# First convolution ahead of the first transposes, the router's exponentials ahead of the gelus, and four steps of the second group and the loop reordered

## The edit

Only the order of the instructions changes, apart from three additional warm-up products (two passes each on TensorE) between the first transposes; the warm-up's target also goes from `y_ps` to `ob_ps`. In the opening, convolution 0 goes ahead of the first transposes, `pairs(0, 0)` ahead of two diagonals, and the additions of the diagonal are spread over the steps. In the second group, the exponentials go ahead of the gelus, and convolutions 2 to 4 and the steps of VectorE move. In the loop, `norm1` of the next group goes behind `weigh(n, 2)`.

```diff
 inputs_T(n, first)                      # TensorE
                 for b in range(GB):
+                    if first and b:
+                        warm(1)
 opening, TensorE
+                convolve(0, 0, True)
                 pe.wait_ge(consts, 1)
-                inputs_T(0)
-                for s in range(6):
+                inputs_T(0, True)
+                for s in range(1, 6):
                     convolve(0, s, True)
...
+                convolve(1, 2)
                 normed_T(0)
-                convolve(1, 2)
+                convolve(1, 3)
                 pe.wait_ge(high_ok, PARTS)
-                pe.wait_ge(low_ok, 1)
+                pe.wait_ge(low_ok, 2)
                 logits(0, range(GB))
                 pe.wait_ge(wl_ok, 2 * CHUNKS)
                 up(0, 0)
                 up(0, 1)
-                convolve(1, 3)
+                convolve(1, 4)
                 up(0, 2)
+                combine_T(0)
                 up(0, 3)
-                combine_T(0)
                 pe.wait_ge(pick_ok, 1)
                 spread(0, 0)
                 spread(0, 1)
-                convolve(1, 4)
                 convolve(1, 5)
-                pe.wait_ge(low_ok, 2)
 opening, ScalarE
-                act.wait_ge(consts, 2)
-                nc.scalar.copy(pickr[:], pick[:]).then_inc(pick_ok, 1)
                 norm1(0)
                 inputs(0, 0)
                 inputs(0, 1)
                 norm1(1)
+                act.wait_ge(consts, 2)
+                nc.scalar.copy(pickr[:], pick[:]).then_inc(pick_ok, 1)
...
                 normed(0)
+                router(0)
                 gelu(0, 0)
                 gelu(0, 1)
-                router(0)
                 gelu(0, 2)
+                combine(0)
                 gelu(0, 3)
-                combine(0)
 opening, VectorE
                 norm1(1)
-                add_diagonal(1)
-                add_diagonal(2)
                 attend(0, 0)
-                add_diagonal(3)
-                for s in range(1, 6):
+                for s in range(1, len(toep_in)):
+                    add_diagonal(s)
                     attend(0, s)
+                attend(0, 4)
+                attend(0, 5)
...
                 attend(1, 1)
+                attend(1, 2)
+                weight_low(b2r[QR:2 * QR], b2_sb[QR:2 * QR], b2r[QR:2 * QR], 4)
                 lows(0)
-                attend(1, 2)
+                attend(1, 3)
                 router_max(0)
                 router_top(0)
                 router_combine(0)
-                attend(1, 3)
                 attend(1, 4)
                 weigh(0, 0, first=True)
-                weight_low(b2r[QR:2 * QR], b2_sb[QR:2 * QR], b2r[QR:2 * QR], 4)
                 attend(1, 5)
                 weigh(0, 1)
 loop, VectorE
-                if nxt:
-                    norm1(t + 1)
                 attend(t, 6)
                 weigh(n, 2)
+                if nxt:
+                    norm1(t + 1)
                 weigh(n, 3)
 opening, GpSimd
                 diagonal(0)
-                pick_rows(1)
+                pairs(0, 0)
                 diagonal(1)
                 diagonal(2)
                 rstd_1(0)
-                pairs(0, 0)
                 pairs(0, 1)
+                pick_rows(1)
                 diagonal(3)
 loop, GpSimd
                 if nxt:
-                    rstd_1(t + 1)
                     pairs(t + 1, 0)
                 low(n, 0)
+                folds(t, 5)
+                if nxt:
+                    rstd_1(t + 1)
                 low(n, 1)
-                folds(t, 5)
                 folds(t, 6)
```

More of the change, by code:

```diff
@@ L280, in product, with inputs_T @@
                 return nc.tensor.matmul(o, al, bh, start=False, stop=stop)
-            def inputs_T(n):
+            def inputs_T(n, first=False):
                 after(pe, cT_ok, n - 1)
                 for b in range(GB):
+                    if first and b:
+                        warm(1)
                     pe.wait_ge(xn_ok, n * GB + b + 1)
@@ L396, in logits, with warm @@
                     m.then_inc(logit_ps, 1)
[L398 to L402, removed]
+            def warm(n):
+                for _ in range(n):
+                    nc.tensor.matmul(ob_ps[1][:, 0:P], ones[:], ones[:], start=True, stop=True)
             def weight_low(w, j):
@@ L515, in last_group @@
                 down(n, range(2, E), True)
-            warm()
+            pe.wait_ge(fill_ok, 1)
+            warm(WARM)
             opening()
@@ L897, in iteration @@
                 n = t - 1
+                attend(t, 6)
+                weigh(n, 2)
                 if nxt:
                     norm1(t + 1)
-                attend(t, 6)
-                weigh(n, 2)
                 weigh(n, 3)
```

## What the kernel has to compute

```python
def xattn(k, v, q, ssm_kernel, D, head_dim):      # k = v = ctx, q = layernorm(x), 16 heads of 8 rows
    kv = einsum('bhil,bhjl->bijhl', k_, v_)
    y = irfft(rfft(kv, 512) * rfft(ssm_kernel, 512), 512)[..., :256]
    return einsum('bijhl,bhil->bjhl', y + kv * D, q_)
def ffn(x):                                       # x = layernorm(x), 8 experts, top 2
    raw = softmax(x @ w_gate); topk_w, idx = top_k(raw, 2)
    combine = sum(one_hot(idx) * softmax(topk_w))
    for e in range(8):
        out += combine[:, e:e+1] * (gelu(x @ W1[e] + b1[e]) @ W2[e] + b2[e])
x = x + xattn(ctx, ctx, layernorm(x), ssm_kernel, D, 8)
x = x + ffn(layernorm(x))
```

## Baseline

| | us |
|---|---|
| time, median of 3 runs (lowest to highest) | 222.19 (221.72 to 223.13) |
| the profiled execution's own time | 222.79 |
| its span in the profile | 221.1 |
| busy TensorE / VectorE / GpSimd / ScalarE | 198.7 / 174.1 / 114.7 / 93.8 |
| TensorE busy, 0 to 46.9 us | 40.18 |
| 46.9 to 65.75 us (18.85 us) | 14.87 |
| 65.75 to 78.58 us (12.83 us) | 9.73 |
| 78.58 to 124.07 us, one loop period (45.49 us) | 43.99 |

### One profiled run, no edit

One profiled execution on the slowest core, in us unless ns is written; L12 is line 12 of the kernel. 1 busy time (PEld: TensorE's weight loads), 2 busy tenths in 40 slices (PEclk: granted clock), 3 DMA queues, 4 the chain that ended last, 5 costly groups with the idle time before them and its releaser, 6 DMA issues.

```text
span 221.1 us, 3678 instructions
## 1 busy us (share of the span) xinstructions
PE 198.7 (90%) x1128; PEld 161.9 (73%) x1128; DVE 174.1 (79%) x468; ACT 93.8 (42%) x172; POOL 114.7 (52%) x143
## 2 busy tenths in 40 slices
PE   8797699979956789999999899999999688999995
PEld 8574456737834567989887579899887577988984
DVE  5799999768279999997779999995789892635631
ACT  3570614264641357360343572802444336347500
POOL 8884887663225499847132988653155820007100
PEclk9969999999999999999999999999999999999999
DMA  6999311011000200000042000000200000020011
GB/s 226 395 349 306 104 20 54 0 20 57 0 0 0 73 0 3 0 0 9 23 139 71 0 0 0 0 0 24 71 0 3 0 1 24 3 71 0 0 39 59
DMA packets 9965, 11.85 MB, mean 54 GB/s; under 512 B 1120, under 2 KB 8416, under 8 KB 9952
## 3 DMA queue, kind: packets, MB, share of 16 engines
q1 hardware_dynamic: 9424, 11.16, 15.7%
q10 hardware_dynamic: 528, 0.52, 0.8%
HBM read 9.59 MB, written 2.10 MB: 53 GB/s over the span
## 4 chain that ended last, share of the span: by engine, by line
PE 45%; DVE 33%; issue 9%; ACT 7%; DMA 2%; POOL 2%; DVEq 1%; ACTq 0%
DVE z L720 7%; PE y_ps L303 7%; PE m_ps L278 5%; DVE z L703 5%; PE m_ps L280 5%; PE m_ps L279 5%; ACT xn L542 4%; DVE z L710 4%; DVE hw L825 4%; DVE st L673 4%; PE y_ps L304 3%; DMA x_sb<-x 2%; PE ob_ps L334 2%; PE tr_ps L394 2%; PE ob_ps L412 2%
## 5 line engine op out<-in xcount | busy, mean ns | idle before, releaser
L303 PE MATMUL y_ps<-kv,toep 128*128 128x320 f32 x128 | 48.1, 458 | 7.1 <-DVE z L710 6.5
L720 DVE TENSOR_TENSOR z<-z 128x512 f32<-128x512 f32 x64 | 46.3, 729 | 0.1
L984 POOL TENSOR_TENSOR z<-z 128x128 f32<-128x128 f32 x32 | 17.8, 556 | 53.5 <-DVE z L720 53.5
L977 POOL TENSOR_TENSOR kv<-kx 128x640 f32<-128x640 f32 x32 | 40.6, 1272 | 0.0
L569 ACT CAST hh<-hw 128x512 fp32r<-128x512 f32 x32 | 19.6, 628 | 39.2 <-DVE hw L825 39.2
L703 DVE TENSOR_TENSOR z<-y_ps,qx 128x320 f32<-128x320 f32 x64 | 30.7, 480 | 3.2 <-PE y_ps L304 3.1
L304 PEld LDWEIGHTS y_ps<-kv,toep 128*128 128x128 f32 x128 | 24.9, 194 | 10.6 <-issue 0.8
L995 POOL TENSOR_TENSOR hl<-hw,hh 128x512 fp32r<-128x512 f32 x16 | 21.0, 1336 | 19.3 <-ACT hh L569 19.3
L303 PEld LDWEIGHTS y_ps<-kv,toep 128*128 128x128 f32 x128 | 21.1, 193 | 13.4 <-DVE z L710 7.1
L825 DVE TENSOR_TENSOR hw<-hg,ob_ps 128x512 f32<-128x512 f32 x32 | 21.1, 680 | 10.0 <-PE ob_ps L334 9.4
L563 ACT ACTIVATE hg<-m_ps,b_sb 128x512 f32<-128x512 f32 x32 | 21.8, 698 | 15.5 <-PE m_ps L280 15.4
(11 more groups left out here) (139 smaller groups left out, 413.2 us busy)
## 6 DMA issues: line engine op xcount, KB each, us to landing
kx<-k SPq DMA_DIRECT2D x8, 384.0 KB, 3.1
toep<-ssm SPq DMA_DIRECT2D x4, 512.0 KB, 7.4
out<-x_sb SPq DMA_DIRECT2D x16, 128.0 KB, 1.7
x_sb<-x SPq DMA_DIRECT2D x1, 1024.0 KB, 11.6
hw<-w SPq DMA_DIRECT2D x2, 512.0 KB, 11.3
hg<-w SPq DMA_DIRECT2D x1, 1024.0 KB, 5.5
x_sb<-x ACTq DMA_DIRECT2D x1, 512.0 KB, 3.9
x_sb<-x SPq DMA_DIRECT2D x1, 512.0 KB, 6.3
```

The costliest lines, as they stand in the source:

```text
L303: nc.tensor.matmul(yp[:, 0:2 * n], toep[:, h, 0:P], k, start=True, stop=False)
L720: nc.vector.tensor_tensor(zz[:, :, 0:n], zz[:, :, 0:n], zz[:, :, n:2 * n], ALU.add).then_inc((fold1, fold2)[k], 1)
L977: nc.gpsimd.tensor_tensor(dst, near, far, ALU.mult).then_inc(kv_ok, 1)
```

## On the chip

The edit cost 0.53% of the run time.

The change made the kernel slightly slower: 223.73 us against 222.19 us, medians of 20 executions each, ratio 1.0053 (95% interval 1.0030 to 1.0077), that is 1.2 us (0.7 to 1.7). The profiled execution of the changed kernel took 221.75 us (span 219.8 us), one of its three shortest; most of the others took 223 to 225 us, so its trace shows less than the typical cost.

The account below looks back on a forecast made before the run. It took VectorE and GpSimd alternating to pace the opening, and a gelu, table-load and exponential chain to hold up TensorE and VectorE in the second group. 222.2 - 5.4 - 0.2 = 216.6 us, range 214.0 to 219.4.

Parts of the forecast that it names:

- I count 0: Opening: early first convolution and spread additions, with `w2` load and cast later, net 0, with 1 us either way.
- about 1 us of slack on VectorE: Opening: VectorE could absorb about 1 us of the later `w2` load and the cast behind it.
- the strongest way to the other side: Late `w2` load stalls the opening 2 to 3 us, late `xn` costs each loop pass 2 us: 223 us.
- Second group, 5.4 us forecast: Second group, exponentials before gelus: TensorE gains 5.0 us, VectorE about 6 us at the loop's start; counted 5.4 us.
- combine weights ready 3.6 us earlier: Second group: with the exponentials first, combine weights ready near 59.0 instead of 62.6 us.
- logits some 0.3 us late: Second group: a cost set against the gain, the logits coming some 0.3 us late.
- The gelus, forecast 2.6 us later: Second group: a cost, gelus starting near 58.0 instead of 55.4 us, just as TensorE wants them.
- the exponential's table load right after the casts of `xh`: Second group: the exponentials' table loads right after the `xh` casts, at 51 us.
- Loop, a gain of 0.2 us forecast: Loop: moments behind `hw` 2 remove TensorE's 1.18 us wait, but `xn` comes later; 0.2 us gained over both passes.
- the wait of the transposes for `qx`: Loop: attention transposes already wait for the `qx` copies behind `xn`, which comes later; no size of its own.

## Review

### Why the prediction was wrong

The forecast was 216.6 us, from a gain of 5.4 us in the second group, 0.2 us in the loop and nothing in the opening. The kernel took 223.73 us, 0.5% more than before. **The main cause is the opening: spreading the additions of the diagonal over steps 1 to 3 delays the `w2` load, whose late arrival holds up all weight casts, and TensorE first waits for them and then, in three of the four traced executions with this opening and nothing put into the wait, runs on at half clock for a time. With the additions alone put back, the changed kernel took 220.51 instead of 224.13 us on the same chip, 3.6 us less (ratios to the kernel before 0.9898 and 1.0037, with intervals that do not meet).**

- **Opening, "I count 0": the step that failed.** The chain was seen (`w2` some 5 us late, the cast behind it) and its price was put at nothing, with about 1 us of slack on VectorE as the reason; but the engine that uses the cast first is TensorE. The profile before held the numbers: the `w1h` cast ended at 25.78 us (23.89 + 1.89) and TensorE's weight split began at 28.69 us, 2.9 us of slack against 5 us or more of delay. The load was issued 5.75 us later (23.16 against 17.41 us), the cast began 5.89 us later, TensorE waited 2.75 us, VectorE 1.85 us after its own slack, and the `xn2` norm came 2.06 us late. The spreading by itself cost nothing up to the wait: the convolution ahead of the weight split ended at 28.98 us, and at 29.24 us with the additions put back. The opening's part alone on the kernel before cost 2.2%, 4.8 us (interval 3.1 to 6.5); why that is more than the 3.6 us stays open, but in its traced execution the cast came 1.06 us later still. The forecast had named the stall, at 2 to 3 us, as the strongest way to the other side, and with it 2 us a pass in the loop, 223 us in all. The stall came as it said; that this sum lies near 223.73 us is in part luck, as a pass lost 0.7 us and not 2 us, and the clock behind the wait was not in it.

- **The clock behind the wait: not in the forecast at all.** In the profiled execution of 221.75 us TensorE waited 2.75 us and the granted clock stayed 1.00; in another, of 224.63 us, it waited 2.85 us for a cast at the same place and the clock fell to its lower level, 0.50 of full speed (1.2 instead of 2.4 GHz) in the stretch from 32 to 36 us. The same convolution matmul pair took 1.27 instead of 0.70 us there, and the `xn2` norm came 2.97 us later. With eleven additional products, whose results nobody uses, put into the wait, the clock stayed 1.00 from 28 to 40 us and the kernel took 222.29 us beside 223.27 us for the kernel before, 1.9 us less than the changed kernel without them, by the ratios 0.9970 and 1.0053. By the Trainium skill, "TensorE: Matmul & The Clock Gate", section "What's actually happening", the gate follows how busy the array has been recently, and the same kernel shows a varying number of matmuls at the lower level from run to run. The two executions agree: the same program and nearly the same wait, with the clock lowered in one only.

- **The first norm, also left out.** The first `kv` product, moved ahead of two diagonals, waited on GpSimd for its input until 5.82 us and pushed the diagonals beside VectorE's moments: three of those small operations took 0.86, 0.60 and 0.56 us instead of 0.15 to 0.20 us, and the first norm began at 10.57 instead of 9.01 us. What the early convolution gained in clock did not make up for the rest of the new opening: with the additions put back the `xn2` norm came at 47.80 us, and the half-clock stretch stood from 15 to 20 us (0.66) instead of from 10 to 15 us. The trace of the kernel before, with 0.66 from 10 to 15 us, has that norm at 47.40 us; another execution of its opening (with the second group alone changed) had a clock of 1.00 there, and the norm at 46.32 us. The Trainium skill, "SBUF — State Buffer", section "SBUF: two separate sides", has VectorE and GpSimd share a pair of ports, which a VectorE operation with two inputs in SBUF or in a two-port mode and a GpSimd operation hold in turn, each for a whole instruction. The lengthened operations agree: they end at 7.10, 7.69 and 8.29 us, and GpSimd's beside them at 7.07, 7.68 and 8.26 us. What this delay cost by itself was not measured: with the additions put back it was still there, and the kernel was 1.0% faster than before.

- **Second group, 5.4 us forecast: right in kind, with one step wrong.** Alone it made the kernel before 1.9% faster, 4.2 us (2.7 to 5.6), so the size is inside the measured interval. In the traces the stretch from the `xn2` norm to the next group's moments fell from 41.18 to 36.57 us with the loop as before, a gain of 4.6 us; with the second group alone changed it was 38.21 us, a gain of 3.0 us, as there the clock fell during the logits. The step of combine weights ready 3.6 us earlier and logits some 0.3 us late failed: counted from the `xn2` norm, the logits began at 5.8 instead of 4.6 us (55.24 less 49.46, and 51.95 less 47.40), as `lows`, which forms the low part `xl` for them, now stood behind an attend and the `b2r` subtraction, and with this part alone the combine weights came only 1.0 us earlier (14.0 instead of 15.0 us). The gelus, forecast 2.6 us later, began 12.7 instead of 8.0 us after the norm in the changed kernel (62.15 less 49.46, and 55.41 less 47.40). The forecast also had the exponential's table load right after the casts of `xh`; there was none, and this stretch has one load of 1.28 us instead of three. By the traces the gain came also from what left VectorE's path behind the router, one more attend and the subtraction, done earlier; no run tried this apart.

- **Loop, a gain of 0.2 us forecast: wrong in sign.** The wait on TensorE (1.18 us in the first pass, 0.55 us in the second) did go, but the moments behind `hw` 2, the third product of `weigh`, delayed `hw` 3 (a new wait of 1.13 us in each pass) and the start of the norm `xn` (in the second pass 13.74 instead of 12.04 us after the copy `cT` of the combine weights). The attention transposes, counted in the same way, which wait for `qx` and through it for `xn`, came at 18.20 instead of 17.76 us. A pass took 46.15 instead of 45.49 us. The forecast named the wait of the transposes for `qx` and then did not charge for it. With the loop put back, a pass took 45.57 us and the kernel 222.17 us beside 223.27 us, 1.2 us less than the change by the ratios.

The three parts (second group, opening, loop) add to -4.2 + 4.8 + 1.2 = +1.8 us, against 1.2 us measured (0.7 to 1.7), well within their intervals. Not tried: a semaphore of its own for `w2`, so that the `w1h` cast need not wait for it.

### What to carry to other kernels

When a reorder delays the release of a buffer, follow the transfer that waits for it to its first consumer and subtract on that consumer's engine: delay, less the time between the data being ready and its use. What is left over is a wait, and a wait of some 3 us on TensorE may cost as much again in clock (here nothing in one traced execution and 3 us in another). Spreading work that releases a buffer looks harmless on the engine that does it, and here it was; finish it early, or give what depends on it a separate wait (which was not tried here).

### What the hardware showed beyond expectation

With the weight casts late, the granted clock from 32 to 36 us was 1.00 behind a wait of 2.75 us and 0.50 behind one of 2.85 us, in two executions of the changed kernel; it was 0.69 behind one of 2.64 us (the changed kernel with its loop put back) and 0.73 behind one of 3.91 us (the opening's part alone). The length of the wait alone therefore does not decide it; what does stays open. The clock fell again behind shorter waits: a 1.60 us wait ahead of the small logits matmuls left means of 0.76 (the first traced execution of the changed kernel) and 0.63 (the second group's part alone) from 55 to 62 us, where the kernel before had 1.00.

What such a fall costs depends on what runs under it. From the `xn2` norm to the next group's moments the changed kernel took 37.12 us with a fall that began behind the logits (86.58 less 49.46) and 37.08 us without one (89.51 less 52.43), as in the latter TensorE waited 1.22 us for a gelu. Where the fall began within the logits, on the chain to the exponential, it was not free: with the additions of the diagonal put back, and with the eleven products in the wait, a pair of logits matmuls took 0.57 instead of 0.36 us, and the same stretch took 38.72 us in both (86.52 less 47.80, and 88.08 less 49.36), 1.6 us more. The fall at 32 us, where TensorE's chain was the one that ended last, cost 3 us. The mean clock of a whole execution therefore does not tell its time: two executions of the changed kernel with 0.984 and 0.983 took 221.75 and 224.63 us.
